# One bank for the neighbour sums, denominators from TensorE on every tile, fp32 probabilities in the last two blocks

## The chip, the cores and the metric

The kernel runs on the 8 cores of one Trainium2 chip. Every core computes the first layer for all 4096 nodes and the second layer for its own 512 nodes; no data passes between cores. The metric is the device time of the slowest core in microseconds (us).

## The reference, cut to what matters

```python
h = relu(layernorm(x))                                   # 4096 x 128
msg = relu((adj @ h) @ W_msg.T + b_msg)                  # adj is 4096 x 4096, fp32
x = x + gru_cell(msg, h)                                 # r, z, n gates, 128 wide
h = relu(layernorm(x))
cos = beta * (h @ h.T) / (norm(h) @ norm(h).T + 1e-7)
P = softmax(cos + (1 - adj) * (-1e9), axis=1)
x = x + P @ h
```

## The kernel before

**Sums over neighbours.** The 4096 nodes are handled in nine blocks: seven of 4 tiles (512 nodes) and two of 2 tiles (256 nodes). For a block, TensorE sums over 32 tiles of neighbours into one bank of PSUM (`aggregate`, L1099); the columns of `adj` come from HBM in 64 loads of 1 MB, each of two pieces of 128x1024. A piece is used in one of two ways. A "whole" piece goes into fp32 matmuls as it was loaded (L1119, two instructions for each matmul). A split piece is first written as two fp16 tiles, by ScalarE (`high`, L510) and VectorE (`low`, L729), and then takes three fp16 matmuls (L1122 to L1124). `WHOLE_LOADS` (L32) says which loads stay whole; the eight loads of block 0 always do. `AHEAD` (L27) says by how many pieces splitting runs ahead of use; there are seven split buffers.

**Two banks for the sums.** Blocks take the banks `AGG[0]` and `AGG[1]` in turn. When a block's sum is ready, ScalarE reads it out as the message (`message`, instruction at L518), and TensorE meanwhile starts the next block in the other bank. It waits only for the message of the block before the last (`wait_chunk`, L1094).

**The rest of a block** is the GRU: products on TensorE (L1129), gates on ScalarE, elementwise work on VectorE, turns on TensorE (L1088), a residual, the norm of the new features with a chain of 12 dependent steps on VectorE (`inverse`, L836), and the keys and values of these nodes. `gT` (L800) is turned back by TensorE (`turn_gru`, L1180).

**Attention** goes tile by tile over 32 tiles: three matmuls of logits (L1212 to L1214), `add_mask` on VectorE (L916), two Exp on ScalarE (`p_hi` in fp16 at L584, `p` in fp32 at L585), `probs_low` (p_lo = p - p_hi) on VectorE (L931), `add_up` (p_sum += p) on VectorE (L925) for the first 28 tiles, and `weigh` on TensorE: 12 fp16 matmuls of 128x128 (L1227 to L1230). Denominators are made in `weigh`: at tile 28 from `p_sum` with a column of ones (fp32), and for the last four tiles from `p_hi` and `p_lo` (L1219). They lie in `DEN`, which is one of the two banks of sums, free when the last message has been read.

**Order.** All engines walk the same slots, one slot for a quarter of a load, 256 slots for the sums and then a tail; each works in order. `STEP`, `PRE_STEP` and `LAST_STEP` say how many slots after a block's end each step of it stands in an engine's queue (for the first seven blocks, the eighth, and the ninth). A tile's logits stand at `SLOT[t]`, and `ADD`, `EXP`, `SUM`, `LOW`, `WEIGH` are the slots after that of its other steps. Within a slot TensorE issues the piece of the sum first, then the products, turns, logits and weighing. `LATE_FILL` gives slots of the tail in which TensorE runs matmuls (L1258) whose result nothing uses.

**The end.** The largest inverse norm of all nodes decides whether a general path has to be taken. `worst_of_nodes` (L871), a turn on TensorE and `choose_path` (L877) make that flag; they stand in the tail between the last two tiles. The path that the flag opens is not taken with this data.

Of the kernel before, what the change touches and what calls it, by code (L numbers as in the profile page):

```python
# [26 lines left out]
AHEAD = 3  # L27
# [4 lines left out]
WHOLE_LOADS = ((), (0, 1, 3, 5, 6), (3, 5), (3, 5), (3, 5), (3, 5), (3, 5), (3, 5, 6))  # L32
# [10 lines left out]
    "msgT": 0, "r, z and hn products": 2, "r, z and hn": 4, "in product": 4, "reset part": 2, "kept part": 8,  # L43
    "candidate's argument": 7, "candidate": 7, "gate": 8, "gru turned": 9, "residual": 9, "norms": 14,
    "values high": 32, "keys turned": 14, "keys high": 16, "keys low": 13, "values low": 30, "norms kept": 24,
# [3 lines left out]
QUERY_STEP = {  # L49
    "h1 normalised": 23, "queries turned": 24, "queries high": 24, "queries low": 25,  # L50
}
PRE_STEP = {
    "msgT": 8, "r, z and hn products": 6, "r, z and hn": 12, "in product": 8, "reset part": 9, "kept part": 9,
    "candidate's argument": 9, "candidate": 12, "gate": 10, "gru turned": 11, "residual": 12, "norms": 19,
    "values high": 39, "keys turned": 20, "keys high": 19, "keys low": 21, "values low": 40, "norms kept": 35,
    "h parts": 4, "centred": 19, "candidate's part": 10, "statistics": 12, "aggregated": 13, "means": 13,
    "inverse": 18, "inverse's end": 26, "lengths": 29, "values": 33,
}
LAST_STEP = {
    "msgT": 6, "r, z and hn products": 14, "r, z and hn": 15, "in product": 18, "reset part": 13, "kept part": 14,  # L60
    "candidate's argument": 15, "candidate": 20, "gate": 19, "gru turned": 27, "residual": 20, "norms": 31,
    "values high": 45, "keys turned": 32, "keys high": 40, "keys low": 38, "values low": 45, "norms kept": 41,
    "h parts": 14, "centred": 27, "candidate's part": 19, "statistics": 20, "aggregated": 20, "means": 20,
    "inverse": 29, "inverse's end": 40, "lengths": 41, "values": 43,
}
EARLY_FILL, FILL_AFTER = (14, 7, 6), (0,)
LATE_FILL = ((22, 56), (28, 68), (37, 10), (50, 24), (69, 60))
# [3 lines left out]
ADD, EXP, SUM, LOW, WEIGH = 1, 6, 6, 6, 14  # L71
SPACING, TAIL_SPACING = 8, 4
SUMMED = NT - R
# [44 lines left out]
def build_program():  # L118
# [91 lines left out]
    p_sum = sb("p_sum", [P, CH])  # L210
# [7 lines left out]
    AGG = [ps[:, 0, :], ps[:, 1, :]]  # L218
# [3 lines left out]
    DEN = AGG[(NB - 1) % 2]  # L222
# [77 lines left out]
    s_sum = sem("probs_summed")  # L300
# [20 lines left out]
    LAST = SLOT[-1] + max(ADD, EXP, SUM, LOW, WEIGH) + 1  # L321
# [7 lines left out]
    FLAG_SLOT = UNITS + LAST_STEP["norms kept"]  # L329
# [5 lines left out]
    ADD_AT, EXP_AT, SUM_AT, LOW_AT, WEIGH_AT = after(ADD), after(EXP), after(SUM), after(LOW), after(WEIGH)  # L335
# [69 lines left out]
    TURN_BANKS = (GA, GC, AGG[1])  # L405
# [57 lines left out]
    def _(pool):  # L463
# [6 lines left out]
        nc.gpsimd.memset(p_sum[:, :], 0.0).then_inc(s_id, 1)  # L470

    @block.scalar
    def _(act):
# [38 lines left out]
        def message(g):  # L512
            act.wait_ge(s_agg, END[g] // 2)
            if g:
                act.wait_ge(s_nps, g)
            else:
                act.wait_ge(s_const, 2)
            nc.scalar.activation(msgT[:, 0:width(g)], AGG[g % 2][:, 0:width(g)], ACT.Relu, bias=bias[:, 0:1],  # L518
                                 scale=msg_scale[:, :]).then_inc(s_msg, 1)
# [48 lines left out]
        def values(o):  # L568
            act.wait_ge(s_hs, o + 1)
            if o:  # L570
                act.wait_ge(s_vl, o)
# [795 lines left out]
```

## Time and profile before

| | |
|---|---|
| Median of 3 runs | 336.16 us (335.36 to 379.67) |
| The profiled execution, device time | 336.32 us |
| Its span, slowest core (core 0) | 334.8 us (all cores 331.6 to 334.8) |
| TensorE matmul busy | 314.9 us, 94% |
| VectorE busy | 283.7 us, 85% |
| ScalarE busy | 207.3 us, 62% |
| HBM over the span | 228 GB/s; DMA queue of the loads 69.3% of 16 engines' time |

Lines of one instruction give its start, its duration and, in brackets, how long its engine was idle before and what ended that. Matmuls overlap: their durations are longer than the time from one start to the next, and the latter is what a stream of them costs. The same holds for back-to-back instructions of VectorE and ScalarE, to a smaller degree.

### The profile page before, as it was taken

The page shows a single profiled execution, that of the slowest core. Times are in us where ns is not written, and L with a number is a line of the kernel's source. Part 1 is how long each engine was busy: PE and PEld are TensorE (multiplying, and loading weights), DVE is VectorE, ACT ScalarE, POOL GpSimd, SP SyncE. Part 2 cuts the span into 40 slices and gives each one's busy share as a digit, 9 for nine tenths or more (in the row PEclk, how much of TensorE's full clock was granted, in tenths as well). Part 3 has the DMA queues.
Part 4 walks back from the last instruction along what each step waited for, and adds up shares of the span by engine and source line. Part 5 has one row for each costly group of instructions (what it writes and reads, how often), then busy time and mean ns, then how long its engine had stood idle before and what let it go on. Part 6 is the DMA issues. An engine that isn't in the chain of part 4 may idle for free.

```text
span 334.8 us, 6413 instructions; the slowest of 8 cores (331.6 to 334.8 us)
## 1 busy us (share of the span) xinstructions
PE 314.9 (94%) x1735; PEld 181.8 (54%) x1735; DVE 283.7 (85%) x609; ACT 207.3 (62%) x390; POOL 1.2 (0%) x9
## 2 busy tenths in 40 slices
PE   3979999999999999999999999999999999998774
PEld 3745554444444554544445445444454678877763
DVE  3586969786989899889988998899889998888944
ACT  2634543455956884688568865887497747456531
POOL 1000000000000000000000000000000000000000
PEclk9999999999999999999999999999999999999898
DMA  6999888687993789768995899499948980300001
GB/s 157 257 343 342 272 301 253 241 277 256 256 350 144 249 276 333 275 219 266 321 326 197 258 311 347 169 292 311 351 144 291 312 288 4 126 1 3 2 0 37
DMA packets 11413, 76.66 MB, mean 229 GB/s; under 512 B 1520, under 2 KB 1648, under 8 KB 2416
## 3 DMA queue, kind: packets, MB, share of 16 engines
q1 hardware_dynamic: 10944, 76.16, 69.3%
q8 instruction: 16, 0.26, 0.3%
q14 instruction: 21, 0.17, 0.2%
q10 hardware_dynamic: 432, 0.07, 0.1%
HBM read 75.96 MB, written 0.26 MB: 228 GB/s over the span
## 4 chain that ended last, share of the span: by engine, by line
PE 78%; DVE 7%; issue 5%; DMA 4%; ACT 3%; DVEq 1%; SPq 0%; ACTq 0%
PE ps L1119 23%; PE ps L1129 11%; PE ps L1122 9%; PE ps L1124 9%; PE ps L1123 9%; DMA xs<-x_nodes 4%; PE ps L1088 3%; PE ps L1258 2%; PE ps L1212 2%; PE ps L1227 2%; PE ps L1214 2%; PE ps L1213 2%; PE ps L1230 2%; PE ps L1229 2%; PE ps L1148 1%
## 5 line engine op out<-in xcount | busy, mean ns | idle before, releaser
L729 DVE SCALAR_TENSOR_TENSOR split_lo<-adj_ring,split_hi 128x1024 f16<-128x1024 f32 x76 | 91.0, 1217 | 0.6 <-ACT split_hi L510 0.6
L1119 PE MATMUL ps<-adj_ring,h_then_message_parts 128*128 128x512 f32 (+1 forms) x216 | 88.7, 546 | 0.6 <-DVE h_then_message_parts L713 0.6
L510 ACT ACTIVATE split_hi<-adj_ring 128x1024 f16<-128x1024 f32 x76 | 75.2, 1042 | 0.0
L1123 PE MATMUL ps<-split_lo,message_parts_hi 128*128 128x512 f16 (+1 forms) x172 | 60.9, 354 | 0.0
L1124 PE MATMUL ps<-split_hi,message_parts_lo 128*128 128x512 f16 (+1 forms) x172 | 60.9, 354 | 0.0
L1122 PE MATMUL ps<-split_hi,message_parts_hi 128*128 128x512 f16 (+1 forms) x172 | 60.9, 354 | 0.0
L1119 PEld LDWEIGHTS ps<-adj_ring,h_then_message_parts 128*128 128x128 f32 x216 | 39.6, 190 | 31.1 <-issue 28.1
L584 ACT ACTIVATE p_hi<-p,p_bias 128x512 f16<-128x512 f32 x32 | 22.9, 716 | 17.5 <-DVE p L916 17.5
L1123 PEld LDWEIGHTS ps<-split_lo,message_parts_hi 128*128 128x128 f16 x172 | 16.8, 98 | 19.1 <-issue 8.3
L1122 PEld LDWEIGHTS ps<-split_hi,message_parts_hi 128*128 128x128 f16 x172 | 16.8, 98 | 16.6 <-issue 6.0
L916 DVE SCALAR_TENSOR_TENSOR p<-ps,keys_part_of_logits,mask_ring 128x512 f32<-128x512 f32 x32 | 23.9, 746 | 2.1 <-PE ps L1214 1.2
L1124 PEld LDWEIGHTS ps<-split_hi,message_parts_lo 128*128 128x128 f16 x172 | 16.8, 98 | 16.0
L1129 PE MATMUL ps<-msgT,wT 128*128 128x512 f32 (+1 forms) x54 | 23.7, 548 | 1.3 <-ACT zT L530 1.3
L1227 PE MATMUL ps<-xs,p_hi 128*128 128x128 f16 x128 | 23.1, 219 | 0.8 <-DVE p_lo L931 0.8
L1129 PE MATMUL ps<-hT_then_keys,wT 128*128 128x512 f32 (+1 forms) x54 | 23.4, 545 | 0.0
L1230 PE MATMUL ps<-xs,p_lo 128*128 128x128 f16 x128 | 23.1, 219 | 0.0
L1229 PE MATMUL ps<-xs,p_hi 128*128 128x128 f16 x128 | 23.1, 219 | 0.0
L585 ACT ACTIVATE p<-p,p_bias 128x512 f32<-128x512 f32 x32 | 22.6, 707 | 0.0
L931 DVE TENSOR_TENSOR p_lo<-p,p_hi 128x512 f16<-128x512 f32 x32 | 21.9, 684 | 0.3 <-ACT p L585 0.3
L534 ACT ACTIVATE nT<-tT,bias 128x512 f32<-128x512 f32 (+1 forms) x9 | 6.1, 675 | 23.6 <-DVE tT L778 23.6
L925 DVE TENSOR_TENSOR p_sum<-p_sum,p 128x512 f32<-128x512 f32 x28 | 19.1, 684 | 0.0
L543 ACT ACTIVATE z<-x_rest,mean_neg 128x128 f32<-128x128 f32 x28 | 9.1, 391 | 15.8 <-DVE mean_neg L833 15.8
(128 smaller groups left out, 442.5 us busy)
## 6 DMA issues: line engine op xcount, KB each, us to landing
adj_ring<-adj_t SPq DMA_DIRECT2D x62, 1024.0 KB, 9.8
mask_ring<-adj_t SPq DMA_DIRECT2D x8, 1024.0 KB, 7.3
xs<-x_nodes SPq DMA_DIRECT2D x2, 512.0 KB, 10.5
xs<-x_nodes SPq DMA_DIRECT2D x1, 768.0 KB, 15.9
wT<-weights_t SPq DMA_DIRECT2D x1, 384.0 KB, 27.1
xs<-x_nodes SPq DMA_DIRECT2D x1, 256.0 KB, 3.6
out_nodes<-x_rest SPq DMA_DIRECT2D x1, 256.0 KB, 2.5
message_weights_by_rows<-weights_t ACTq DMA_DIRECT2D x1, 64.0 KB, 3.8
```

The costliest lines, as they stand in the source:

```text
L510: nc.scalar.activation(split_hi[:, split_buffer(n), :], piece(n), ACT.Copy, scale=A_SCALE).then_inc(s_hi, 1)
L584: nc.scalar.activation(p_hi[:, t % PB, :], p32[:, t % PB, :], ACT.Exp, bias=p_bias[:, :], scale=NEG)
L729: nc.vector.scalar_tensor_tensor(out=split_lo[:, split_buffer(n), :], in0=piece(n), scalar=A_SCALE, in1=split_hi[:, split_buffer(n), :], o ...
L916: nc.vector.scalar_tensor_tensor(out=p32[:, t % PB, :], in0=LOG[t % 2], scalar=part[:, t:t + 1], in1=masks(g)[:, t % Q, :], op0=ALU.mult, ...
L1119: last = nc.tensor.matmul(sums, lhsT=u0[:, j, :], rhs=piece(n)[:, part], start=j == 0, stop=j == NT - 1)
L1122: nc.tensor.matmul(sums, lhsT=u0_hi[:, j, :], rhs=hi, start=j == 0, stop=False)
L1123: nc.tensor.matmul(sums, lhsT=u0_hi[:, j, :], rhs=lo, start=False, stop=False)
L1124: last = nc.tensor.matmul(sums, lhsT=u0_lo[:, j, :], rhs=hi, start=False, stop=j == NT - 1)
L1129: return nc.tensor.matmul(dst, lhsT=wT[:, w, :], rhs=rhs, start=start, stop=stop, skip_group_check=True)
L1227: nc.tensor.matmul(sums, lhsT=block_cols(hi, r), rhs=vals_hi[:, t, :], start=t == 0 and r == 0, stop=False, skip_group_check=True)
L1229: nc.tensor.matmul(sums, lhsT=block_cols(hi, r), rhs=vals_lo[:, t, :], start=False, stop=False, skip_group_check=True)
L1230: last = nc.tensor.matmul(sums, lhsT=block_cols(lo, r), rhs=vals_hi[:, t, :], start=False, stop=final, skip_group_check=True)
```

## The change

- All blocks sum into one bank, `AGG`; the other bank is `DEN` for the whole kernel. `wait_chunk` now waits for the message of the block just finished.
- `p_sum` and its 28 additions on VectorE go. `weigh` makes the denominators of each of the tiles 0 to 27 with eight more matmuls of one column (four blocks of `p_hi`, four of `p_lo`).
- The last two blocks (tiles 28 to 31) keep one fp32 probability tile and fp32 values: no `p_hi`, `p_lo`, `values_high` or `values_low`; `weigh` has four fp32 matmuls of one column and four of 128.
- `WHOLE_LOADS` names 11 loads of the blocks after the first, where it named 18. By blocks of eight loads, from the second on: 4, 1, 1, 1, 0, 1, 3 (before 5, 2, 2, 2, 2, 2, 3). `AHEAD` is 4.
- The steps of the blocks stand in other slots; `weigh` stands one slot earlier and `Exp` one later; the last two tiles stand four slots earlier; the fills are 52 and 80 matmuls (before 56, 68, 10 and 24 were reached).
- The last block's norms and `worst_of_nodes` come after the last `add_mask`, and `choose_path` after the output is staged.

```diff
-AHEAD = 3
+AHEAD = 4
-WHOLE_LOADS = ((), (0, 1, 3, 5, 6), (3, 5), (3, 5), (3, 5), (3, 5), (3, 5), (3, 5, 6))
+WHOLE_LOADS = ((3, 5, 6, 7), (0, 2, 3, 6), (6,), (4,), (6,), (), (3,), (3, 6, 7))
 STEP = {
-    "msgT": 0, "r, z and hn products": 2, "r, z and hn": 4, "in product": 4, "reset part": 2, "kept part": 8,
-    "candidate's argument": 7, "candidate": 7, "gate": 8, "gru turned": 9, "residual": 9, "norms": 14,
+    "msgT": 0, "r, z and hn products": 0, "r, z and hn": 5, "in product": 3, "reset part": 2, "kept part": 6,
+    "candidate's argument": 5, "candidate": 9, "gate": 6, "gru turned": 8, "residual": 8, "norms": 14,
...
-    "h parts": -1, "centred": 13, "candidate's part": 8, "statistics": 9, "aggregated": 9, "means": 9, "inverse": 13,
-    "inverse's end": 14, "lengths": 15, "values": 28,
+    "h parts": -8, "centred": 14, "candidate's part": 6, "statistics": 8, "aggregated": 8, "means": 8, "inverse": 14,
+    "inverse's end": 18, "lengths": 18, "values": 24,
...
 LAST_STEP = {
-    "msgT": 6, "r, z and hn products": 14, "r, z and hn": 15, "in product": 18, "reset part": 13, "kept part": 14,
+    "msgT": 3, "r, z and hn products": 15, "r, z and hn": 15, "in product": 20, "reset part": 13, "kept part": 13,
...
-    "values high": 45, "keys turned": 32, "keys high": 40, "keys low": 38, "values low": 45, "norms kept": 41,
-    "h parts": 14, "centred": 27, "candidate's part": 19, "statistics": 20, "aggregated": 20, "means": 20,
-    "inverse": 29, "inverse's end": 40, "lengths": 41, "values": 43,
+    "values high": 47, "keys turned": 28, "keys high": 38, "keys low": 34, "values low": 53, "norms kept": 48,
+    "h parts": 12, "centred": 26, "candidate's part": 18, "statistics": 20, "aggregated": 22, "means": 24,
+    "inverse": 25, "inverse's end": 35, "lengths": 37, "values": 40,
 }
-LATE_FILL = ((22, 56), (28, 68), (37, 10), (50, 24), (69, 60))
+LATE_FILL = ((23, 52), (28, 80), (67, 60))
-ADD, EXP, SUM, LOW, WEIGH = 1, 6, 6, 6, 14
+ADD, EXP, LOW, WEIGH = 1, 7, 6, 13
-SUMMED = NT - R
+WHOLE_FROM = TILE0[NB - 2]
-    AGG = [ps[:, 0, :], ps[:, 1, :]]
+    AGG = ps[:, 0, :]
-    DEN = AGG[(NB - 1) % 2]
+    DEN = ps[:, 1, :]
...
         def probs(t):
-            nc.scalar.activation(p_hi[:, t % PB, :], p32[:, t % PB, :], ACT.Exp, bias=p_bias[:, :], scale=NEG)
+            if t < WHOLE_FROM:
+                nc.scalar.activation(p_hi[:, t % PB, :], p32[:, t % PB, :], ACT.Exp, bias=p_bias[:, :], scale=NEG)
...
-        def add_up(t):
-            nc.vector.tensor_tensor(p_sum[:, :], p_sum[:, :], p32[:, t % PB, :], ALU.add).then_inc(s_sum, 1)
...
-            if s == FLAG_SLOT:
-                worst_of_nodes()
-            if s == FLAG_SLOT + 5:
-                choose_path()
             if s in ADD_AT:
                 add_mask(ADD_AT[s])
+                if ADD_AT[s] == NT - 1:
+                    norms_high(NB - 1)
+                    keep_norms(NB - 1)
+                    worst_of_nodes()
...
         output(s_pv, s_o)
+        choose_path()
...
         def wait_chunk(c):
-            if c >= 2:
-                pe.wait_ge(s_msg, c - 1)
+            if c:
+                pe.wait_ge(s_msg, c)
...
+        def add_whole(t, probs):
+            for r in range(R):
+                last = nc.tensor.matmul(block_cols(OUT, r), lhsT=block_cols(probs, r), rhs=xs[:, t, :], start=False,
+                                        stop=t == NT - 1, skip_group_check=True)
+            return last
+
         def weigh(t):
...
+            if t < WHOLE_FROM:
+                add_to_denominators(hi, ones16, t == 0, False)
+                add_to_denominators(lo, ones16, False, False)
+            else:
+                last = add_to_denominators(p32[:, t % PB, :], ones, False, t == NT - 1)
...
+            if t < WHOLE_FROM:
+                add_weighted(t, hi, lo).then_inc(s_pv, 1)
+            else:
+                add_whole(t, p32[:, t % PB, :]).then_inc(s_pv, 1)
...
             if s in WEIGH_AT:
+                if WEIGH_AT[s] == NT - 1:
+                    pe.wait_ge(s_worst, 1)
+                    pe.wait_ge(s_t, NB)
+                    turn(block_cols(GA, 0), m_rep[:, 0, :]).then_inc(s_worst_ps, 1)
                 weigh(WEIGH_AT[s])
```

## Rows read from the trace of the kernel before

**Rows 1.** The page: its head.
```profile
span 334.8 us, 6413 instructions; the slowest of 8 cores (331.6 to 334.8 us)
```

**Rows 2.** By stretch: length; busy PE, PEld, DVE, ACT, POOL (counts); clock; DMA; GB/s.
```profile
157.13:191.27 34.14, 33.97 (x169) 16.91 (x168) 32.13 (x59) 24.65 (x43) 0.00 (x0) 1.00 0.83 275
...
297.90:314.05 16.15, 13.25 (x148) 10.52 (x145) 14.24 (x36) 9.70 (x23) 0.00 (x0) 1.00 0.01 2
314.05:323.10 9.05, 9.05 (x130) 9.03 (x131) 5.74 (x24) 3.11 (x9) 0.00 (x0) 0.81 0.01 2
```

**Rows 3.** Longest waits (total, times, longest): VectorE 100 to 280, TensorE 40 to 300.
```profile
DVE tT L789 <- ACT nT L534: 1.9, 6, 0.3
...
PE ps L1088 <- issue: 0.9, 5, 0.2
```

**Rows 4.** Timeline of TensorE (start, duration): whole and split matmuls, a turn.
```profile
104.60 2.74 PE L1119 MATMUL ps<-adj_ring,h_then_message_parts 128*128 128x512 f32 x6
...
158.53 0.38 PE L1122 MATMUL ps<-split_hi,message_parts_hi 128*128 128x512 f16 x1
158.75 0.38 PE L1123 MATMUL ps<-split_lo,message_parts_hi 128*128 128x512 f16 x1
...
170.21 0.38 PE L1124 MATMUL ps<-split_hi,message_parts_lo 128*128 128x512 f16 x1
170.76 0.63 PE L1088 MATMUL ps<-ident,gT 128*128 128x128 f32 x4 [0.17 <-issue]
```

**Rows 5.** Timeline: one-column matmuls, and the weighing behind them.
```profile
319.71 1.00 PE L1219 MATMUL ps<-ones,p_sum 128*128 128x1 f32 x8
320.58 0.24 PE L1219 MATMUL ps<-ones,p_hi 128*128 128x1 f16 x4
...
320.78 0.22 PE L1227 MATMUL ps<-xs,p_hi 128*128 128x128 f16 x1
320.84 0.22 PE L1229 MATMUL ps<-xs,p_hi 128*128 128x128 f16 x1
```

**Rows 6.** Groups by form (busy us, mean ns): weight loads of those matmuls.
```profile
L1219 PEld LDWEIGHTS ps<-ones,p_hi 128*128 128x128 f16 x16 | 0.9, 101 | 0.8 <-issue 0.8
```

**Rows 7.** Timeline: a block's last sum and its message; a hop from ScalarE to TensorE.
```profile
156.60 0.38 PE L1124 MATMUL ps<-split_hi,message_parts_lo 128*128 128x512 f16 x1
...
157.13 0.78 ACT L518 ACTIVATE msgT<-ps,bias,message_scale 128x512 f32<-128x512 f32 x1 [0.90 <-PE ps L1124]
...
305.74 0.47 ACT L530 ACTIVATE zT<-ps,b_half 128x256 f32<-128x256 f32 x1
...
306.36 0.67 PE L1129 MATMUL ps<-msgT,wT 128*128 128x256 f32 x2 [0.91 <-ACT zT L530]
```

**Rows 8.** Timeline of VectorE and ScalarE: splitting, and the sum of probabilities.
```profile
149.71 3.49 DVE L729 SCALAR_TENSOR_TENSOR split_lo<-adj_ring,split_hi 128x1024 f16<-128x1024 f32 x3
...
153.79 0.68 DVE L925 TENSOR_TENSOR p_sum<-p_sum,p 128x512 f32<-128x512 f32 x1
154.39 2.28 DVE L903 SCALAR_TENSOR_TENSOR mask_ring<-mask_ring,one_less_own_max 128x2048 f32<-128x2048 f32 x1
...
154.25 1.99 ACT L510 ACTIVATE split_hi<-adj_ring 128x1024 f16<-128x1024 f32 x2
```

**Rows 9.** Timeline of the tail: VectorE's last sum of probabilities, TensorE, the output.
```profile
312.06 0.69 DVE L925 TENSOR_TENSOR p_sum<-p_sum,p 128x512 f32<-128x512 f32 x1
...
314.05 0.41 PE L1088 MATMUL ps<-ident,gT 128*128 128x128 f32 x2 [0.92 <-DVE gT L800]
314.29 5.59 PE L1258 MATMUL ps<-q_hi 128*128 128x128 f16 x68
...
321.45 0.39 PE L1088 MATMUL ps<-ident,z 128*128 128x128 f32 x2
...
323.75 0.38 PE L1212 MATMUL ps<-q_hi,hT_then_keys 128*128 128x512 f16 x1
...
330.56 1.13 DVE L1039 SCALAR_TENSOR_TENSOR x_rest<-ps,denominators_inverted,x_own 128x128 f32<-128x128 f32 x4 [0.51 <-PE ps L1230]
```

More of the change, by code:

```diff
@@ L48 @@
+    "candidate's argument": 5, "candidate": 9, "gate": 6, "gru turned": 8, "residual": 8, "norms": 14,
+    "values high": 28, "keys turned": 14, "keys high": 21, "keys low": 17, "values low": 29, "norms kept": 22,
+    "h parts": -8, "centred": 14, "candidate's part": 6, "statistics": 8, "aggregated": 8, "means": 8, "inverse": 14,
+    "inverse's end": 18, "lengths": 18, "values": 24,
 }
 QUERY_STEP = {
-    "h1 normalised": 23, "queries turned": 24, "queries high": 24, "queries low": 25,
+    "h1 normalised": 24, "queries turned": 24, "queries high": 25, "queries low": 25,
@@ L51 @@
 }
 PRE_STEP = {
[L53 to L57, printed above, removed]
+    "msgT": 3, "r, z and hn products": 5, "r, z and hn": 12, "in product": 8, "reset part": 4, "kept part": 6,
@@ L58 @@
+    "candidate's argument": 9, "candidate": 15, "gate": 10, "gru turned": 11, "residual": 10, "norms": 18,
+    "values high": 38, "keys turned": 19, "keys high": 21, "keys low": 22, "values low": 48, "norms kept": 39,
+    "h parts": 5, "centred": 18, "candidate's part": 10, "statistics": 12, "aggregated": 13, "means": 13,
+    "inverse": 18, "inverse's end": 26, "lengths": 29, "values": 31,
 }
 LAST_STEP = {
-    "msgT": 6, "r, z and hn products": 14, "r, z and hn": 15, "in product": 18, "reset part": 13, "kept part": 14,
@@ L65 @@
+    "candidate's argument": 14, "candidate": 21, "gate": 18, "gru turned": 27, "residual": 20, "norms": 33,
+    "values high": 47, "keys turned": 28, "keys high": 38, "keys low": 34, "values low": 53, "norms kept": 48,
+    "h parts": 12, "centred": 26, "candidate's part": 18, "statistics": 20, "aggregated": 22, "means": 24,
+    "inverse": 25, "inverse's end": 35, "lengths": 37, "values": 40,
 }
 EARLY_FILL, FILL_AFTER = (14, 7, 6), (0,)
-LATE_FILL = ((22, 56), (28, 68), (37, 10), (50, 24), (69, 60))
+LATE_FILL = ((23, 52), (28, 80), (67, 60))
@@ L320, in build_program @@
     TILE_AT = {s: t for t, s in enumerate(SLOT)}
-    LAST = SLOT[-1] + max(ADD, EXP, SUM, LOW, WEIGH) + 1
+    LAST = SLOT[-1] + max(ADD, EXP, LOW, WEIGH) + 1
     ORDER = load_order()
@@ L570, in values @@
             if o:
-                act.wait_ge(s_vl, o)
+                act.wait_ge(s_vl, min(o, block_of(WHOLE_FROM)))
             for r in range(BLOCKS[o]):
-                last = nc.scalar.activation(h1[:, r, :], z1[:, r, :], ACT.Copy, scale=h_scale[:, r:r + 1])
+                value = h1[:, r, :] if TILE0[o] < WHOLE_FROM else xs[:, TILE0[o] + r, :]
+                last = nc.scalar.activation(value, z1[:, r, :], ACT.Copy, scale=h_scale[:, r:r + 1])
             last.then_inc(s_h1, 1)
@@ L631, in _ @@
                 values(AT["values"][s])
-            if s in AT["values high"]:
+            if s in AT["values high"] and TILE0[AT["values high"][s]] < WHOLE_FROM:
                 values_high(AT["values high"][s])
@@ L1011, in _ @@
                 queries_low()
-            if s in AT["lengths"]:
+            if s in AT["lengths"] and AT["lengths"][s] < NB - 1:
                 norms_high(AT["lengths"][s])
-            if s in AT["norms kept"]:
+            if s in AT["norms kept"] and AT["norms kept"][s] < NB - 1:
                 keep_norms(AT["norms kept"][s])
-            if s in AT["values low"]:
+            if s in AT["values low"] and TILE0[AT["values low"][s]] < WHOLE_FROM:
                 values_low(AT["values low"][s])
@@ L1114, in aggregate @@
                 at = CH * (u % H) + w * (j - first)
-                sums, part = AGG[c % 2][:, 0:w], slice(at, at + w)
+                sums, part = AGG[:, 0:w], slice(at, at + w)
                 if whole(n):
```

78 lines of the change are left out of this document (31 added, 47 removed).

## The prediction

> **What bounds the kernel now.** I read the page's head first: the slowest core's span is 334.8 us [rows 1], 1.5 us under the execution's own 336.32. Then busy time by stretch, with the edges laid at the messages. The middle blocks repeat with a period of 34.14 us; in one of them TensorE is busy 33.97 us and VectorE 32.13 [rows 2]. Both look full, so the waits have to say which one leads. Between 100 and 280 us VectorE never waits for TensorE: its longest wait is 0.3 us, for ScalarE's candidate, which itself waits for VectorE [rows 3]. TensorE, between 40 and 300 us, waits about 0.2 us a block, for the turned gate [rows 3]; by starts it is 170.76 - (170.21 + 0.216) = 0.33 us [rows 4]. So VectorE's queue sets the period by a hair: its 32.13 us and some 2.0 us of gaps between dependent steps are the 34.14, and TensorE has 0.33 us to spare in each. A saving on one engine alone is worth that much and no more.
>
> After the last sum at 297.90 comes a tail of 36.9 us to the end of the span, where chains of short steps count: 16.15 us to the turn of the last gate, with VectorE busy 14.24, then 9.05 us in which TensorE's fills stand ahead of the keys and the granted clock averages 0.81 [rows 2].
>
> **Prices of TensorE.** Six whole instructions take 2.74 us with the last one's 0.59 in it, so one starts every 0.43 us and a 512-wide matmul of two costs 0.86 [rows 4]. The three of a split one start 0.216 apart (158.53, 158.75) and cost 0.65 [rows 4]. A load of four such pairs is 0.84 us cheaper on TensorE when split.
>
> **Part 1, seven more loads split.** TensorE: 7 x 0.84 = -5.9 us. VectorE pays: three `low` in 3.49 us, 1.22 for the last, are 1.14 each, so 14 pieces cost +15.9; ScalarE pays 14 x 0.95 = +13.3 [rows 8] and has the room, 24.65 busy of 34.14 [rows 2].
>
> **Part 2, denominators.** VectorE loses 28 additions of 0.60 (153.79 to 154.39) [rows 8], -16.8 us; a block loses four, -2.4, and gains one load, +2.3, so VectorE's period is about 33.7 with the inverse chain spread over five slots (three of its gaps of 0.1 filled). Only the block with no whole load gains two and needs 35.9. TensorE gains eight one-column matmuls on 28 tiles: the eight in front of a weighing start at 320.58 and the next matmul at 320.78, 0.025 us each [rows 5]. That is 0.2 us a tile, 5.6 in all, 0.8 a block. Their weights load in 101 ns as the profile models it, once for each matmul [rows 6], but four such pairs pass in 0.1 us, so loads overlap. Lower bound 0.2 us a tile; upper bound, every load exposed, 0.8. I take 0.2: these rows are the very instruction.
>
> The Trainium skill, "TensorE: Matmul & The Clock Gate", section "LDWEIGHTS (loading the stationary operand)", says that a weight load's time goes with the number of weight columns and not with the work done on them, 107 ns for 128 by its formula; by it the denominators would cost about 24 us instead of 5.6 (estimate from that page), which speaks against this change. The rows above disagree with it.
>
> **Part 3, one bank.** At each of eight block changes TensorE now waits until the message is read. Its last matmul starts at 156.60 and the next could at 156.82; the message starts at 157.13 and takes 0.78, to 157.91 [rows 7]. The hop back is the one from `zT` to its product: 305.74 + 0.47 to 306.36, 0.15 us [rows 7]. So 158.06 - 156.82 = 1.24 us. What is queued behind: everything of TensorE, next the gates' products, which ScalarE awaits. What covers it: with `WEIGH` 13 a weighing of 0.67 + 0.2 us stands in the last slot of a block, after its last sum, at six of the eight changes; the first two (slots 32 and 64) have no tile to weigh. Cost 2 x 1.24 + 6 x 0.37 = 4.7 us. Bounds: 0 if the wait is hidden elsewhere, 9.9 (8 x 1.24) if the weighing covers nothing. ScalarE must be there in time: today it idles 0.90 us before the message [rows 7].
>
> **Up to the last sum.** Block 0: +1.2 (its change). Block 1: 1.24 - 0.84 = +0.4. Blocks with one load more split: -0.84 + 0.8 + 0.37 = +0.33, and TensorE's wait of 0.33 goes since VectorE needs only 33.7: 0. The block with no whole load: VectorE 35.9, 1.75 above the period; a piece of lead (`AHEAD` 4) is two slots, 2 x 0.65 us of sums with logits or a weighing of 0.65 to 0.87 in them, about 2 us, so the lead takes it up: 0 (bounds 0 and +1.75). The last two blocks: 0.4 for the change and 0.2 x 4 weighings: +1.2. Sum +2.8, against -5.9 + 4.8 + 4.7 = +3.6 counted by TensorE alone less the waits that go. Other moves of steps (products of the gates two slots earlier, `h parts` seven) change the order and not the work; I give them 0, with 0.5 us a block either way.
>
> **Part 4, the tail.** To the last gate's turn: three additions of `p_sum` leave VectorE's queue, the last at 312.06 [rows 9], 1.8 us. From the turn to the keys' turn it is 321.45 - 314.05 = 7.40 now: turn 0.24, 68 fills 5.42 (0.080 each, part of it at the lower clock level, 1.2 GHz; TensorE had waited 0.92 us for the gate just before), then 1.74 of denominators and weighing [rows 5, 9]. After: turn 0.24, tile 28 in fp32, 80 fills. The fp32 one-column matmuls are eight instructions in 0.87 us (319.71 to 320.58) [rows 5]; the eight of 128 columns aren't in these rows, bounded by 0.056 (the fp16 step) and 0.216 (a 512-wide fp16) each, and I take the 0.109 of the neighbours with the same fp32 weights: 0.87. The 80 fills cost 4.5 (0.056) to 6.4 (0.080): 6.5 to 8.4 in all, I take 7.4: 0. Then tile 29 in fp32 stands between the keys and the last logits, 0.24 + 1.74 against 1.65 now: +0.3. The end: two fp16 Exps, two `p_lo` and the flag's steps leave the path between the last logits (323.75) and the output (330.56), and two fp32 weighings of 1.74 instead of 0.87 enter it; step by step with the same durations the output starts about 0.8 earlier. The tail: -1.8 + 0.3 - 0.8 = -2.3; bounds -4.5 (all additions and low parts were on the path) and 0 (the fills hide it).
>
> **Sum.** 336.3 + 2.8 - 2.3 = 336.8 on the profiled execution; it lies 0.2 above the median of the runs, so 336.7 us.
>
> **Rivals.**
> - *The message comes late* (slower). ScalarE works in order, and one load more in a block is 1.9 us of `high` ahead of the message; `values_high` also moves in front of it. That uses up the 0.90 us of idle time [rows 7], the message starts 1 to 1.5 us later, and TensorE stands still that much longer at seven changes: +9, 346 us. It decides once ScalarE reaches the message over 0.9 us after the last sum. Against it: in a block ScalarE has 9 us free [rows 2]. Chance 0.17.
> - *One-column matmuls cost a weight load* in the full stretches, where nothing has run ahead of TensorE: 0.8 instead of 0.2 us a tile, +17 us, 353. Against it: 0.025 us [rows 5]. Chance 0.05.
> - *VectorE's queue is the tail* (faster): all its lifted work counts there (four `p_sum`, two `p_lo`, two value tiles, the flag's steps), -6, and block changes hide behind VectorE, so that the front gives nothing back: 336.3 - 6 - 0.6 = 329.7. For it: 14.24 of 16.15 us busy [rows 2]. Against it: fills set the next nine us. Chance 0.13.
> - My forecast, gains and losses that cancel within a few us: 0.65.
>
> Two per cent, about 6.7 us, is what a measurement of this kernel can tell from no change. Faster by more 0.12, within 0.67, slower 0.21. The range 330.5 to 343.5 takes in most of the bounds (TensorE's 0 and 9.9 at the changes, 0 and -4.5 in the tail) and leaves out the two slow rivals' upper part and half the fast one.
>
> **What would show it.** `low` 90 times, at 1.14; one-column matmuls at 0.025 between starts; TensorE idle before the first sum of a block 0.4 us, ended by `msgT`, and 1.2 at the first two; period near 34.1 with VectorE no longer ahead of it; last sum near 300.5; from it to the last gate's turn 14.4; the output staged some 30 us after the last sum (330.56 - 297.90 = 32.7 now) [rows 9]. I'm wrong if TensorE's gap at the changes is above 1 us on average, if a tile's denominators take over 0.4, or if the period falls below 33.5.

## The result, and the profile after

The changed kernel takes 343.44 us, the median of 4 runs (342.26 to 343.93), against 335.76 before: a ratio of 1.0233, 95% interval [1.0203, 1.0263]. It is slower by 2.3%, where 336.7 us and no change were forecast; 343.44 lies at the upper edge of the range. Single runs in which the cores of one die show a lower clock, as the one of 379.67 us of the kernel before, are left out of the ratios. The profiled execution took 343.58 us. Its page begins, and among its groups has:

```profile
span 342.0 us, 6767 instructions; the slowest of 8 cores (338.6 to 342.0 us)
...
L728 DVE SCALAR_TENSOR_TENSOR split_lo<-adj_ring,split_hi 128x1024 f16<-128x1024 f32 x90 | 107.7, 1216 | 0.0
```

Against [rows 1] the span is 7.2 us longer. Laid out by stages, with the edges at starts in TensorE's and VectorE's timelines (block 0 is the first of nine blocks of nodes; the output is the instruction that makes `x_rest` last):

| Stage | before, core 0 | after, core 3 | difference | forecast |
|---|---|---|---|---|
| start to the end of the last sum | 297.9 | 303.0 | +5.1 | +2.8 |
| to the last gate's turn | 16.15 | 14.45 | -1.7 | -1.8 |
| to the last keys' turn | 7.40 | 6.56 | -0.8 | 0 |
| to the output | 9.11 | 11.54 | +2.4 | -0.5 |
| output to the end of the span | 4.22 | 6.47 | +2.2 | 0 |

The loss is in three places: the long stretch of sums, the last step before the output, and what comes after the output. Means over the eight cores say the same of the first: 297.0 and 302.5 us.

**The sums.** The windows of one block from message to message (length, then busy PE, PEld, DVE, ACT, POOL, clock, DMA share, GB/s), then of the four tail stages:

```profile
160.60:195.73 35.13, 34.13 (x209) 17.44 (x206) 32.91 (x58) 26.54 (x46) 0.00 (x0) 1.00 0.85 275
...
303.02:317.47 14.45, 14.01 (x183) 11.10 (x181) 11.78 (x30) 8.52 (x20) 0.00 (x0) 1.00 0.00 1
317.47:324.02 6.55, 6.55 (x98) 6.51 (x99) 3.06 (x17) 2.11 (x7) 0.00 (x0) 1.00 0.01 3
324.02:335.57 11.55, 10.07 (x61) 8.82 (x57) 3.46 (x15) 2.46 (x5) 0.00 (x0) 0.75 0.01 2
...
335.57:342.04 6.47, 0.00 (x0) 0.00 (x0) 1.48 (x6) 0.00 (x0) 0.00 (x0) 0.50 0.13 47
```

The period has gone from 34.14 [rows 2] to 35.13, and both engines have slack now. TensorE's waits between 60 and 290 us (total, times, longest) say for what:

```profile
PE ps L1081 <- DVE gT L799: 3.0, 5, 0.7
PE ps L1115 <- ACT msgT L514: 2.9, 6, 1.2
```

The second row is the one bank: TensorE waits for the message. The first is the turn of the gate's result, for which TensorE stood still 0.2 us a time before [rows 3] and now up to 0.7. Around one block's change and its gate, TensorE's timeline (start, duration):

```profile
160.28 0.24 PE L1210 MATMUL ps<-ones,p_hi 128*128 128x1 f16 x4
160.39 0.24 PE L1210 MATMUL ps<-ones,p_lo 128*128 128x1 f16 x4
160.49 0.22 PE L1218 MATMUL ps<-xs,p_hi 128*128 128x128 f16 x1
...
161.10 0.22 PE L1221 MATMUL ps<-xs,p_lo 128*128 128x128 f16 x1
161.63 0.38 PE L1115 MATMUL ps<-split_hi,message_parts_hi 128*128 128x512 f16 x1 [0.32 <-ACT msgT L514]
...
172.19 0.38 PE L1117 MATMUL ps<-split_hi,message_parts_lo 128*128 128x512 f16 x1
173.26 0.63 PE L1081 MATMUL ps<-ident,gT 128*128 128x128 f32 x4 [0.69 <-DVE gT L799]
```

The eight one-column matmuls take 160.49 - 160.28 = 0.21 us. The message costs 161.63 - 161.10 - 0.056 = 0.47 us by starts, behind a weighing that covers part of it. The gate costs 173.26 - 172.19 - 0.216 = 0.85 us by starts; it was 0.33 [rows 4]. VectorE's timeline over the same stretch shows why the gate is not there:

```profile
165.13 1.21 DVE L728 SCALAR_TENSOR_TENSOR split_lo<-adj_ring,split_hi 128x1024 f16<-128x1024 f32 x1
166.27 0.68 DVE L770 SCALAR_TENSOR_TENSOR tT<-rT,qn 128x512 f32<-128x512 f32 x1
...
167.88 1.22 DVE L728 SCALAR_TENSOR_TENSOR split_lo<-adj_ring,split_hi 128x1024 f16<-128x1024 f32 x1
169.01 0.68 DVE L777 TENSOR_TENSOR tT<-ps,tT 128x512 f32<-128x512 f32 x1
169.61 1.21 DVE L728 SCALAR_TENSOR_TENSOR split_lo<-adj_ring,split_hi 128x1024 f16<-128x1024 f32 x1
...
172.21 0.69 DVE L799 TENSOR_TENSOR gT<-dT,tT 128x512 f32<-128x512 f32 x1 [0.17 <-DVE tT L788]
```

Two split pieces stand between the gate's first step (166.27) and the gate (172.21), and one more piece stands just ahead of them. Counted from the start of the message, the gate is ready after 172.21 + 0.69 - 160.60 = 12.30 us. In the kernel before, in the block of [rows 4, 7], the gate is

```profile
169.71 0.69 DVE L800 TENSOR_TENSOR gT<-dT,tT 128x512 f32<-128x512 f32 x1 [0.17 <-DVE tT L789]
```

and ready after 169.71 + 0.69 - 157.13 = 13.27 us. So the gate now comes 0.97 us earlier. But TensorE, whose turn of it was moved one slot forward and whose sums are cheaper, is due at 172.41, 11.81 us after the message, where it was due after 170.43 - 157.13 = 13.30: 1.49 us earlier. The order in TensorE's program moved forward further than VectorE's, by the 0.52 us that the wait has grown.

**The end.** TensorE's and VectorE's timeline from the last logits:

```profile
327.12 0.38 PE L1205 MATMUL ps<-q_hi,hT_then_keys 128*128 128x512 f16 x1
...
328.87 1.05 PE L1210 MATMUL ps<-ones,p 128*128 128x1 f32 x8 [1.38 <-ACT p L583]
...
329.78 2.06 PE L1228 MATMUL ps<-xs,p 128*128 128x128 f32 x8
...
333.41 2.05 PE L1228 MATMUL ps<-xs,p 128*128 128x128 f32 x8
...
335.57 1.13 DVE L1028 SCALAR_TENSOR_TENSOR x_rest<-ps,denominators_inverted,x_own 128x128 f32<-128x128 f32 x4 [1.73 <-PE ps L1228]
336.61 0.28 DVE L879 TENSOR_REDUCE worst_norm_inv<-ps 128x1 f32<-128x128 f32 x1
336.77 0.34 SPq L446 DMA_DIRECT2D out_nodes<-x_rest  x1
337.00 0.15 DVE L880 TENSOR_SCALAR eps_counts_flag<-worst_norm_inv 128x1 int32<-128x1 f32 x1
```

TensorE is idle 1.38 us after the last logits, and then its fp32 weighings take 2.06 us. Windows of that stretch have the clock as the third number from the end:

```profile
324.00:327.50 3.50, 3.49 (x28) 2.51 (x25) 1.59 (x8) 1.08 (x3) 0.00 (x0) 1.00 0.01 2
327.50:328.87 1.37, 0.00 (x1) 0.03 (x1) 1.24 (x4) 0.87 (x2) 0.00 (x0) 1.00 0.00 0
328.87:330.00 1.13, 1.13 (x9) 1.13 (x10) 0.47 (x2) 0.52 (x1) 0.00 (x0) 0.88 0.00 0
330.00:332.00 2.00, 2.00 (x11) 2.00 (x11) 0.00 (x0) 0.00 (x0) 0.00 (x0) 0.50 0.03 8
```

The granted clock is 1.00 up to the idle time, 0.88 in the first microsecond after it and then 0.50, 1.2 GHz, which is the lower of the two levels, to the end of the span. On core 1, where the clock stayed full, the same stage takes 8.87 us instead of 11.54. Behind the output the flag of the path is made (`choose_path`, L879 and L880), and 4.9 us pass from there to the end of the span. In the kernel before the flag is ready at 328.3, before the output at 330.56. Most of the 4.9 us is one instruction that stands in no timeline above, but in the view of its source line: TensorE's sequencer (PEldq) compares the flag and branches over the general path (shortest, median and longest in ns, first and last start in us).

```profile
L1333 PEldq COMPARE_BRANCH  x1: 3660/3660/3660, 338.1 to 338.1; - x1
```

It ends at 341.7, 0.3 us ahead of the end of the span, and so it does on all eight cores, 0.3 to 0.4 us ahead.

**From the last sum to the gate.** This stage came out as forecast, 14.45 us, but not as reasoned. ScalarE's last message starts 2.08 us after the last sum in the kernel before and 0.84 after it now:

```profile
299.70 0.38 ACT L556 ACTIVATE hT_then_keys<-ps 128x256 f16<-128x256 f32 x1 [0.61 <-PE ps L1088]
299.98 0.56 ACT L518 ACTIVATE msgT<-ps,bias,message_scale 128x256 f32<-128x256 f32 x1
```

```profile
303.86 0.55 ACT L514 ACTIVATE msgT<-ps,bias,message_scale 128x256 f32<-128x256 f32 x1
```

Before, it stood behind the keys of the eighth block, for which ScalarE waited; now `msgT` stands at 3 slots after the block's end and not at 6. From the message to the turn it is 13.61 us instead of 14.07.

### The profile page after: what moved, and what is told of

It is laid out like the page before. It is cut to its first block, busy times and chain, and to the rows that moved or that the text cites. A ratio compares the mean times of both kernels' runs of the same rounds, so it can differ in the third digit from the quotient of the medians.

```text
span 342.0 us, 6767 instructions; the slowest of 8 cores (338.6 to 342.0 us)
## 1 busy us (share of the span) xinstructions
PE 316.9 (93%) x1937; PEld 186.4 (54%) x1937; DVE 278.9 (82%) x589; ACT 216.8 (63%) x398; POOL 0.8 (0%) x8
## 4 chain that ended last, share of the span: by engine, by line
PE 68%; DVE 12%; issue 8%; DMA 5%; ACT 3%; DVEq 1%; SPq 1%; ACTq 0%
PE ps L1112 16%; PE ps L1122 10%; PE ps L1115 8%; PE ps L1117 8%; PE ps L1116 8%; DMA mask_ring<-adj_t 5%; DVE split_lo L728 4%; PE ps L1081 3%; PE ps L1260 2%; PE ps L1210 2%; PE ps L1203 2%; PE ps L1228 2%; PE ps L1205 2%; PE ps L1204 2%; ACT msgT L514 1%
## 5 line engine op out<-in xcount | busy, mean ns | idle before, releaser
L728 DVE SCALAR_TENSOR_TENSOR split_lo<-adj_ring,split_hi 128x1024 f16<-128x1024 f32 x90 | 107.7, 1216 | 0.0
L506 ACT ACTIVATE split_hi<-adj_ring 128x1024 f16<-128x1024 f32 x90 | 90.8, 1045 | 5.5 <-PE ps L1117 4.4
L1115 PE MATMUL ps<-split_hi,message_parts_hi 128*128 128x512 f16 (+1 forms) x200 | 71.5, 358 | 3.0 <-ACT msgT L514 2.9
L1117 PE MATMUL ps<-split_hi,message_parts_lo 128*128 128x512 f16 (+1 forms) x200 | 71.5, 358 | 0.0
L1116 PE MATMUL ps<-split_lo,message_parts_hi 128*128 128x512 f16 (+1 forms) x200 | 71.5, 358 | 0.0
L1112 PE MATMUL ps<-adj_ring,h_then_message_parts 128*128 128x512 f32 (+1 forms) x160 | 63.9, 531 | 1.9 <-ACT msgT L514 1.3
L1112 PEld LDWEIGHTS ps<-adj_ring,h_then_message_parts 128*128 128x128 f32 x160 | 29.0, 190 | 21.8 <-issue 19.6
L582 ACT ACTIVATE p_hi<-p,p_bias 128x512 f16<-128x512 f32 x28 | 19.9, 710 | 8.2 <-DVE p L915 8.2
L1220 PE MATMUL ps<-xs,p_hi 128*128 128x128 f16 x112 | 20.1, 218 | 0.0
L1218 PE MATMUL ps<-xs,p_hi 128*128 128x128 f16 x112 | 20.1, 218 | 0.0
L922 DVE TENSOR_TENSOR p_lo<-p,p_hi 128x512 f16<-128x512 f32 x28 | 19.2, 687 | 0.4 <-issue 0.3
L903 DVE SCALAR_TENSOR_TENSOR mask_ring<-mask_ring,one_less_own_max 128x2048 f32<-128x2048 f32 x8 | 18.3, 2283 | 0.0
L570 ACT ACTIVATE h<-z,h_scale 128x128 f32<-128x128 f32 x28 | 8.9, 390 | 13.2 <-DVE h_scale L859 13.2
```

The source lines that it names most:

```text
L506: nc.scalar.activation(split_hi[:, split_buffer(n), :], piece(n), ACT.Copy, scale=A_SCALE).then_inc(s_hi, 1)
L728: nc.vector.scalar_tensor_tensor(out=split_lo[:, split_buffer(n), :], in0=piece(n), scalar=A_SCALE, in1=split_hi[:, split_buffer(n), :], o ...
L1112: last = nc.tensor.matmul(sums, lhsT=u0[:, j, :], rhs=piece(n)[:, part], start=j == 0, stop=j == NT - 1)
L1115: nc.tensor.matmul(sums, lhsT=u0_hi[:, j, :], rhs=hi, start=j == 0, stop=False)
L1116: nc.tensor.matmul(sums, lhsT=u0_hi[:, j, :], rhs=lo, start=False, stop=False)
L1117: last = nc.tensor.matmul(sums, lhsT=u0_lo[:, j, :], rhs=hi, start=False, stop=j == NT - 1)
```

## The experiments

The numbers of a stage are read as in the table above; those quoted without a core agree on all eight within 0.3 us. The kernel before took 335.0 to 335.8 us beside the different runs. So a ratio compares better than a time, and the intervals of the ratios are 0.5 to 1.7 us to either side.

**The flag's path, alone.** In the changed kernel `choose_path` goes back in front of the output's wait.

```
+        choose_path()
         dve.wait_ge(s_dps, 1)
         output(s_pv, s_o)
-        choose_path()
```

> The changed kernel with one edit: the flag that chooses the path is computed before the output is staged instead of after it. Theory (the branch is exposed): in the profile of the changed kernel TensorE's compare-and-branch takes 3.66 us and starts only when the flag is written, 1.6 us after the output began; all engines then meet at the end. With the flag earlier it starts when the last weighing has been issued, some 2.4 us sooner, and from the first output instruction to the end of the span it takes 4.1 us instead of 6.5: 343.4 - 2.4 = 341.0 us. Rival (the store of the output sets the end): the store and its wait end 3.3 us after the output began in both, so no more than 0.5 us is gained: 343 us.

Measured: 341.55 us, ratio 1.0206 [1.0185, 1.0226], 1.9 us less than the changed kernel by the times and 0.9 by the ratios, which alone would not be clear of their intervals. The stage is clearer: from the output to the end it takes 4.0 to 4.3 us on six cores instead of 6.4 to 6.8, and 5.6 and 5.9 on cores 3 and 6, where SyncE's wait for the store of the output ends late. And the opposite edit on the kernel before, `choose_path` taken out of the slots and put behind the output:

```
-            if s == FLAG_SLOT + 5:
-                choose_path()
...
         output(s_pv, s_o)
+        choose_path()
```

> The kernel before with one edit, the flag's path chosen behind the output instead of five slots behind the flag. Theory that TensorE's compare and branch over the general path then stands behind the output and is exposed: from output to the end 4.1 us becomes 6.5, the time 335.0 becomes 337.4 us. Rival, that the branch is hidden by the output's transfer and the 2 us of the changed kernel's end come from elsewhere: no difference.

Measured: 338.07 us, ratio 1.0077 [1.0054, 1.0100], 2.7 us more; 6.3 to 7.0 us from the output to the end. Its VectorE timeline beside that of the first edit, whose flag is set ahead of the output:

```profile
328.58 1.13 DVE L1037 SCALAR_TENSOR_TENSOR x_rest<-ps,denominators_inverted,x_own 128x128 f32<-128x128 f32 x4 [0.51 <-PE ps L1229]
329.63 0.28 DVE L879 TENSOR_REDUCE worst_norm_inv<-ps 128x1 f32<-128x128 f32 x1
330.01 0.15 DVE L880 TENSOR_SCALAR eps_counts_flag<-worst_norm_inv 128x1 int32<-128x1 f32 x1
```

```profile
331.28 0.15 DVE L880 TENSOR_SCALAR eps_counts_flag<-worst_norm_inv 128x1 int32<-128x1 f32 x1
...
334.30 1.12 DVE L1028 SCALAR_TENSOR_TENSOR x_rest<-ps,denominators_inverted,x_own 128x128 f32<-128x128 f32 x4 [1.73 <-PE ps L1228]
```

By the stage behind the output the place of the flag's path is worth 2.4 us in the changed kernel (on the six cores) and 2.6 in the kernel before (means over the cores). VectorE's two flag steps take 0.5 us (329.63 to 330.16), the rest comes after the flag. TensorE's branch with the flag late, in the kernel before, and with the flag early, in the changed kernel:

```profile
L1326 PEldq COMPARE_BRANCH  x1: 3932/3932/3932, 331.2 to 331.2; - x1
```

```profile
L1333 PEldq COMPARE_BRANCH  x1: 3347/3347/3347, 332.1 to 332.1; - x1
```

The branch takes as long in either place, 3.3 to 4.1 us in all the traces. With the flag late it starts behind the output (328.58) and ends last, at 335.1 of 335.4. With the flag early it starts ahead of the output (334.30) and is over at 335.5 of 339.9, and the store ends last. In the kernel before it is only just hidden: it starts at 330.26 and ends 0.7 us ahead of the end. So the branch, with nothing left to hide it, is what the late flag costs. The Trainium skill, "Runtime: NRT & Kernel Launch", section "Instruction fetch mechanics", says that a taken branch to a target outside the engine's window of fetched instructions must wait for a DMA to bring it. A branch of over 3 us agrees with such a stall; no row here shows the fetch itself.

**The clock at the end, alone.** 24 fills are put between the last logits and the second last weighing, in place of the entry for slot 67, which falls behind the last slot and issues nothing (132 fills ran in the changed kernel, 52 + 80).

```
-LATE_FILL = ((23, 52), (28, 80), (67, 60))
+LATE_FILL = ((23, 52), (28, 80), (41, 24))
```

> The changed kernel with 24 more fill matmuls on TensorE between the last logits and the second to last weighing. Theory (the clock falls there): in the profile of the changed kernel TensorE idles 1.4 us before that weighing, the granted clock of the last 9.4 us averages 0.75, and the last fp32 weighings take twice their time; with TensorE kept at work the clock stays at 1.0 until the output, 1.5 to 2 us are gained on the slowest core, 341.7 us. Rival (the fall has nothing to do with that gap, or the fills only delay): no gain, 343.4 us or up to 1 us more.

Measured: 341.09 us, ratio 1.0185 [1.0161, 1.0209], 2.4 us less than the changed kernel by the times and 1.6 by the ratios. From the keys' turn to the output it takes 8.87 us on every core. The window of the last weighings, and TensorE's timeline in it:

```profile
325.00:334.40 9.40, 7.54 (x71) 6.49 (x71) 4.18 (x16) 2.08 (x4) 0.00 (x0) 0.99 0.01 2
```

```profile
327.12 1.50 PE L1260 MATMUL ps<-q_hi 128*128 128x128 f16 x24
328.66 1.02 PE L1210 MATMUL ps<-ones,p 128*128 128x1 f32 x8
329.55 1.14 PE L1228 MATMUL ps<-xs,p 128*128 128x128 f32 x8
```

The fills stand in the 1.4 us in which TensorE had been idle; the clock is 0.99 instead of 0.75 and the weighing takes 1.14 instead of 2.06. The loss of this stage is the clock, and nothing in the weighings themselves.

**The gate's turn, later.** The turn and what hangs on it go two slots back in TensorE's and VectorE's order, in the first seven blocks.

```
-... "gate": 6, "gru turned": 8, "residual": 8, ... "keys turned": 14, ...
+... "gate": 6, "gru turned": 10, "residual": 10, ... "keys turned": 16, ...
-... "statistics": 8, "aggregated": 8, "means": 8, ...
+... "statistics": 10, "aggregated": 10, "means": 10, ...
```

> The changed kernel with the turn of the gates two slots later on TensorE in the first seven blocks (gru turned, residual, statistics, aggregated, means 8 to 10, keys turned 14 to 16). Theory (TensorE stands in front of a gate that VectorE's queue makes late): TensorE has 0.85 us of idle time before that turn in three middle blocks and 4.9 us in six; with two slots of sums put before it, 1.3 us, the idle time goes and the period falls from 35.1 to about 34.4: 343.4 - 4 = 339.5 us. Rival (VectorE sets the period, TensorE waits somewhere whatever the order): the wait turns up before another instruction of TensorE and the time changes by less than 1 us.

Measured: 345.10 us, ratio 1.0285 [1.0255, 1.0315], slower. The waits for the gate did go, from 4.9 us to 1.2 by starts, and the first six periods, 208.4 us together, came to 206.0. But the two short blocks behind them, 19.2 and 19.9 us in the changed kernel, took 21.0 and 22.0, and TensorE's waits between 230 and 300 us begin with

```profile
PE ps L1115 <- ACT msgT L514: 3.0, 2, 2.4
```

The message of a short block waits in ScalarE's queue behind the later steps of the seventh block:

```profile
280.85 1.28 ACT L539 ACTIVATE z<-x_rest,mean_neg 128x128 f32<-128x128 f32 x4 [3.07 <-DVE mean_neg L832]
...
284.68 0.55 ACT L514 ACTIVATE msgT<-ps,bias,message_scale 128x256 f32<-128x256 f32 x1
```

ScalarE stands 3.07 us for the seventh block's mean (1.70 in the changed kernel), and its norm and a tile's two Exps fill the time up to the message, for which TensorE waits 2.4 us. The gate's wait was real and could be taken away, but not by moving the seventh block's steps into the short ones.

**Fewer split loads.** The changed kernel with the whole loads of the kernel before, and its lead of three pieces.

```
-AHEAD = 4
+AHEAD = 3
-WHOLE_LOADS = ((3, 5, 6, 7), (0, 2, 3, 6), (6,), (4,), (6,), (), (3,), (3, 6, 7))
+WHOLE_LOADS = ((), (0, 1, 3, 5, 6), (3, 5), (3, 5), (3, 5), (3, 5), (3, 5), (3, 5, 6))
```

> The changed kernel with WHOLE_LOADS and AHEAD as before (18 whole loads behind the first block instead of 11, 3 pieces of lead). TensorE gets 5.9 us more of sums, VectorE 15.9 us and ScalarE 13.3 us less of splitting. Theory (split pieces in VectorE's queue ahead of the gate make it late): TensorE's wait before the turn of the gate falls from 4.9 us in all to under 2.6, and the time is 343.4 + 5.9 - 2.5 = 346.8 us. Rival (the gate is late because its products come only after the awaited message): the waits stay at 4.9 us, 349.3 us. Second rival (VectorE sets the period outright): the period falls by over 1 us in spite of the added sums, under 341 us.

Measured: 347.21 us, ratio 1.0361 [1.0333, 1.0389]. TensorE's sums cost 5.9 us more, and its waits for the gate fall from 4.9 to 1.8 us by starts, so that the way from the first block's sum to the last one's is 3.1 us longer and not 5.9. Its waits between 60 and 290 us no longer name the gate, and begin with

```profile
PE ps L1115 <- ACT msgT L514: 2.4, 5, 1.2
```

With TensorE slower and VectorE less loaded the gate is in time. Splitting seven loads bought 5.9 us of TensorE and gave 3 back at the gate. From the last sum to the last gate's turn this run takes 15.6 us on every core, though the additions of `p_sum` are gone from it as well.

**What the denominators cost, and what the one bank costs.** First the eight one-column matmuls of tiles 0 to 27 are left out, so that the denominators lack these tiles (four matmuls at tile 28, not shown here, open the sums instead); then, in addition, the sums alternate between two banks again.

```
             if t < WHOLE_FROM:
-                add_to_denominators(hi, ones16, t == 0, False)
-                add_to_denominators(lo, ones16, False, False)
+                pass
...
```

> The changed kernel without the eight one-column matmuls of tiles 0 to 27 (the denominators of these tiles are left out; four one-column matmuls against the identity stand at tile 28 in their place). Theory that the denominators cost TensorE their own 0.2 us a tile and no more: 28 x 0.2 = 5.6 us less work on TensorE, of which the stretch ahead of the gate's turn in each block (a quarter of it) goes into a longer wait for the gate: 4 us less, 339.5 us. Rival, that VectorE sets the blocks' period and TensorE's work doesn't matter: the waits for the gate grow by the same 5 us, 343 us. Rival, that a one-column matmul costs a whole weight load: over 20 us less.

Measured: 343.70 us, ratio 1.0254 [1.0209, 1.0299], no difference to the changed kernel.

```
-    AGG = ps[:, 0, :]
+    AGG = [ps[:, 0, :], ps[:, 1, :]]
...
-            if c:
-                pe.wait_ge(s_msg, c)
+            if c >= 2:
+                pe.wait_ge(s_msg, c - 1)
...
```

> As the kernel without the denominators of tiles 0 to 27, and the sums over neighbours again alternate between two banks, so that TensorE waits for the message before the last one and not for the last one. Theory that the one bank costs what TensorE waits for the message in the trace of the changed kernel (5.6 us in all, 0.5 in most blocks): where the wait for the gate takes none of it, 5.6 us under the kernel without denominators; as the message itself is no earlier, and the gate hangs on it, TensorE then stands at the gate instead in the long blocks (0.5 us each), and only the first two changes (1.4 and 1.3 us) and some of the short blocks' gain: 2.5 to 3.5 us. Rival, that all of it goes to the gate: no difference.

Measured: 340.01 us, ratio 1.0134 [1.0085, 1.0184], 3.7 us less than without the denominators alone. TensorE's waits between 60 and 290 us, first without denominators, then with two banks as well:

```profile
PE ps L1115 <- ACT msgT L514: 4.2, 6, 1.2
PE ps L1081 <- DVE gT L799: 4.0, 5, 0.9
```

```profile
PE ps L1081 <- DVE gT L799: 5.8, 6, 1.1
PE ps L1122 <- ACT zT L526: 1.3, 2, 0.9
```

Without the denominators TensorE has 4.6 us less to do up to the last sum, but the way there is only 1.8 us shorter (245.2 instead of 246.95): the rest turns into longer waits for the message (2.9 to 4.2) and for the gate (3.0 to 4.0). Those 1.8 us are lost again in the tail, where the keys' turn came 7.5 to 9.1 us after the gate's, with a granted clock of 0.82 on core 6. The denominators thus cost 1.8 us of the way, and not the 24 of a whole weight load each: the rival of that name is out. The one bank costs 3.7 us of the way (245.2 to 241.5, the means over the cores), of the 7.1 us by starts that TensorE waited for messages: the waits for the gate take 2.4 us back, and a new one for the gates' activation 0.9.

**Three edits together.** The flag's path in front of the output, the 24 fills, and the later turn in the first six blocks only.

```
+LATER_STEP = dict(STEP)
+LATER_STEP.update({"gru turned": 10, "residual": 10, "statistics": 10, "aggregated": 10, "means": 10, "keys turned": 16})
...
+    if b < NB - 3:
+        return LATER_STEP
...
```

> The changed kernel (343.44 us) with three edits together: the flag's path chosen before the output's wait (worth 1.9 us alone), 24 fills between the last logits and the second last weighing (worth 2.4 us alone, keys' turn to output 8.87 us on every core), and the turn of the gate's result with what hangs on it two slots later in the first six blocks only, not in the seventh. Theory that TensorE's waits for the gate are the lost time of the long blocks: periods near 34.2 us there as with the later turn in seven blocks, the two short blocks again near 19.2 and 19.9 us, so about 2 us off the way from the first block's sum to the last one's, and 343.4 - 1.9 - 2.4 - 2 = 337 us. Rival, that the later turn only moves the wait into whatever block follows the last one moved: that way as long as it was (247 us), and 339 us.

Measured: 336.99 us, ratio 1.0052 [1.0032, 1.0072]. The way from the first sum to the last is 244.7 us instead of 246.95, with the short blocks at 19.4 and 19.9 us; keys' turn to output is 8.87, output to end 4.0 to 4.3, on every core. TensorE's waits between 60 and 290 us:

```profile
PE ps L1119 <- ACT msgT L518: 2.7, 5, 1.2
PE ps L1085 <- ACT z L543: 0.9, 2, 0.6
```

The gate is gone from the list and the one bank's message is left. With the three causes taken away, 2.3% behind the kernel before has become 0.5%. That the short blocks are back at their length, with the seventh block's steps where they had been, agrees with the reading of the run with the later turn in seven blocks.

**Fewer fills before the keys.** The last keys' turn seemed to stand behind the fills; so, in that kernel, 60 of them instead of 80, and the last block's low part of the keys earlier in VectorE's queue.

```
-LATE_FILL = ((23, 52), (28, 80), (41, 24))
+LATE_FILL = ((23, 52), (28, 60), (41, 24))
```

> The kernel with the three edits (337.0 us) with 60 fills instead of 80 between the last gate's turn and the keys' turn, and the last block's keys low ahead of the seventh step of its inverse roots in VectorE's queue. Theory that the last keys' turn stands behind the fills: 20 x 0.058 = 1.2 us earlier, from the gate's turn to the keys' turn 5.4 instead of 6.56 us, 1.1 us off the time: 335.9 us, level with the kernel before. Rival, that VectorE's chain of inverse roots holds the logits' use instead: from the keys' turn to the output 1.2 us longer, 337 us.

Measured: 336.52 us, ratio 1.0022 [1.0006, 1.0038]. Gate's turn to keys' turn is 5.44 us instead of 6.56, and the stage behind it stays 8.87: the fills were on the path. The same in the kernel before, 48 instead of 68:

> The kernel before with 48 fills instead of 68 between the last gate's turn and the keys' turn, and the last block's keys low two slots earlier in VectorE's queue. Theory that the last keys' turn stands behind the fills, not behind its input (20 fills of 0.058 us): keys' turn 1.2 us earlier, of which VectorE's chain of inverse roots for the lengths lets the logits' use come forward by 1.0 us: 335.3 - 1.0 = 334.3 us. Rival, that this chain or the clock (fewer fills ahead of it) takes it back: no difference, 335.3 us.

Measured: 336.06 us, ratio 0.9994 [0.9973, 1.0015], no difference. The keys' turn comes 5.58 us after the gate's, where five cores of the kernel before had 5.78 already, and the way from there to the output is 9.4 to 10.5 instead of 9.1. No version tried here is faster than the kernel before.

## Why the prediction was wrong

**What held.** `low` ran 90 times. The denominators cost TensorE 0.2 us a tile as [rows 5] had it (0.21 in the row above). The rule of the Trainium skill, "TensorE: Matmul & The Clock Gate", section "LDWEIGHTS (loading the stationary operand)", gives 107 ns for one weight load, near the 101 ns that the profile models [rows 6]; as the price of each matmul of a stream it disagrees with the 0.21 us for eight and with the run without them. Sums: 160.4 to 154.5 us by starts, the forecast -5.9. Message: 1.44 and 1.34 us at the first two changes, 0.3 to 0.6 at the others, 5.6 in all, where 4.7 was said (1.24, and 0.37). ScalarE was idle 1.59 us before the message of the block shown; it had no idle time before two of the eight, where TensorE waited 0.58 and 0.29 us, so the late message of the first rival did not happen. None of the three signs of being wrong appeared (gap at the changes 0.7 us on average, 0.2 a tile, periods of 34.1 to 35.2): they watched the new costs and not the handshake that failed.

**What came out largely by luck.** From the last sum to the last gate's turn 14.4 was forecast, and it is 14.45. The reason given was the three additions of `p_sum`, 1.8 us. But 1.24 of the 1.70 us go with the earlier message, a move of a step, and those were put at 0; no run moves that step alone. That leaves 0.46 for the additions, and the run with fewer split loads, which lacks them too, takes 13.96 us from the message to the turn, 0.1 less than before.

**The step that failed in the front** is "TensorE's wait of 0.33 goes since VectorE needs only 33.7", with the moves of other steps at "0, with 0.5 us a block either way". VectorE's own period is near the 33.7 that were said: with two banks and no denominators, where TensorE waits for the gate 1 us in each block and VectorE leads, periods are 33.7 to 34.3 us in four of the six long blocks. But TensorE doesn't wait for VectorE's total; it waits for one instruction in VectorE's queue. The turn went from slot 9 to slot 8 of TensorE's order and the gate on VectorE from 8 to 6, with split pieces in front of it. The waits for the gate went from 2.6 us to 4.9 in place of to about 0, by starts. In the block shown the sum is now TensorE's work of 33.80 + 0.48 (message) + 0.85 (gate) = 35.13; the forecast, 34.14 - 0.33 - 0.84 + 0.80 of work, had 33.77 + 0.37. From the start to the last sum that makes, against the +2.8 forecast: -5.9 (sums) + 4.6 (denominators) + 5.6 (message) + 2.2 (gate) - 1.1 (two smaller waits that went) = +5.4, where the means over the cores differ by 5.5. Of the miss of 2.7, the waits other than the message make 1.9, as they were to fall by 0.8 (3.6 less 2.8) and grew by 1.1, and the mis-sized message 0.9.

**The steps that failed in the tail** are two. The forecast left out what the move of `choose_path` to the end of VectorE's queue releases: it counted the flag's steps only as leaving the path between logits and output (in the -0.8) and put no price on what waits for the flag after the output. That is TensorE's branch: +2.2 us here, and 2.4 and 2.6 by the two runs. And it priced the last two fp32 weighings at full clock; the idle 1.38 us before them, with the late fills of the kernel before (10 and 24 in slots 37 and 50) gone, let the clock fall: 8.87 became 9.4 to 11.5 on seven of the eight cores, and the slowest core sets the time. At full clock the stage goes from 9.11 to 8.87, -0.2, where -0.5 was said. The size of the fp32 matmuls was near: 0.79 for eight of one column and 1.00 for eight of 128 in the chain of waits, with 0.87 each assumed.

On the slowest cores the span grew by 7.2 us where 2.8 - 2.3 = 0.5 was forecast. The miss of 6.7 is, by the table: 2.3 in the front, 0.1 to the gate's turn, 2.9 at the last weighings and 2.2 behind the output, less 0.8 to the keys' turn, where the clock stayed full (1.00 against 0.81 [rows 2]).

## What to carry to other kernels

When work moves off an engine, don't compare its total with the period; ask where in its in-order queue the one instruction stands that another engine is waiting for, and how far each side of that handshake moved. Price what waits for an instruction that moves behind the last output: a flag set there puts the whole branch behind it on the end of the kernel. And when fills are dropped, look at each idle gap that they covered, as the work behind it runs at the clock that they held.

## What was not expected of the hardware

An idle time of 1.38 us behind a stretch of TensorE at full clock was followed, on core 3, by the lower level to the end of the span; the other cores, with the same program and the same idle time, lost between 0 and 2.2 us in that stage. The eight fp32 matmuls of a weighing take 1.00 us at the upper level and 1.92 us at the lower one. TensorE's compare-and-branch over the general path takes 3.3 to 4.1 us in every trace, where ScalarE's and SyncE's take 0.05; with the flag behind the output 2.4 and 2.6 us of it lengthened the two kernels. And in the kernel before, the same program reaches the keys' turn after 5.78 us on five cores and 7.40 on three, by the clock alone, so that its time is set by cores that lose 1.6 us there.
